# Edge placement done inside the coupled sweep of a graph network, with cell targets kept in DRAM

### What does this kernel compute?

```python
edge_index = jnp.stack([src, dst])
x = _layernorm(x + _L0_gnn_ref(x, edge_index, edge_attr_4, edge_attr_32, ...))           # weighted edges
x = _layernorm(x + _L1_gnn_ref(x, edge_index, edge_weight1, edge_attr_3, edge_attr_5, W))  # coupled edges
x = _layernorm(x + _L2_gnn_ref(x, edge_index, W1, b1, W2, b2))                             # two convolutions
x = _layernorm(x + _L3_gnn_ref(x, edge_index, edge_attr_4, edge_attr_8, ...))            # weighted edges

# coupled: outer products of the harmonics of an edge with the features of its source, mixed by W
base = jnp.einsum('ijk,ei,emj->emk', CG[le, ln, lo], sh[le], feats[ln])
msg[lo] = msg[lo] + jnp.einsum('io,eik->eok', W[idx], base)
agg0 = jax.ops.segment_sum(msg[0].reshape(E, M), tgt, num_segments=N)
# a convolution
msgs = norm[:, None] * xw[row]
out = jax.ops.segment_sum(msgs, col, num_segments=n_nodes)
```

### Which lines change?

The placement stage is gone. Each round of the coupled sweep places one superblock as well: DVE computes the bins behind the product of block 1 and the ranks behind that of block 3, ScalarE (ACT) multiplies the one-hot of the ranks by source and target numbers with 50 small activations, and TensorE counts and places between its scatters. The window of a block is added two blocks later instead of four, before the product and not behind it, and five PSUM banks of windows become three. The cells of targets are stored to DRAM, each number four times, and read back by the two cell sweeps. A short stage, `count_rest`, forms what is left over for the convolutions.

```diff
-LAG = 4
+LAG = 2
+GONE = 1048576.0
...
-        cells = dram("cell_sources", [COVERED, BINS * CAP], BF16)
+        cells = dram("cell_sources", [1 + SUPERS, BINS * CAP], BF16)
+        targets = dram("cell_targets", [1 + SUPERS, P, CELL_TILES * SAME], BF16)
...
-            coupled_edges(nc, a, k, x1)
+            coupled_edges(nc, a, k, x1, cells, targets)
-            place_edges(nc, a, k, lo_row, cells, missed_row)
+            count_rest(nc, k, missed_row)
...
@@ coupled_edges, SyncE
+                def round_of(g, i, following):
+                    n = g * DEEP + DEEP
+                    sp.wait_ge(msg_ready, n + 1)
+                    fill(0, following * DEEP)
+                    sp.wait_ge(msg_ready, n + 2)
+                    fill(1, following * DEEP + 1)
+                    sp.wait_ge(step, g * STEPS + (ONCE + 1))
+                    sources(following)
+                    store_cell(i, g)
+                    sp.wait_ge(msg_ready, n + 3)
+                    fill(2, following * DEEP + 2)
+                    store_dst(i, g)
+                    for s in range(3, DEEP):
+                        sp.wait_ge(msg_ready, n + (s + 1))
+                        fill(s, following * DEEP + s)
...
@@ coupled_edges, TensorE
+                def scatter(g, s):
+                    pe.wait_ge(msg_ready, g * DEEP + (s + 1 + DEEP))
+                    for c in range(2):
+                        for t in range(TILES):
+                            mm = pe.matmul(win_ps[s][0:OCH, c * WINDOW:(c + 1) * WINDOW],
+                                           prod[s][:, t, c * OCH:(c + 1) * OCH], onehot[s][:, t, :],
+                                           start=(t == 0), stop=(t == TILES - 1))
+                    mm.then_inc(spread, 1)
+                def place(g):
+                    pe.wait_ge(at_ready, g + 1)
+                    pe.wait_ge(copied, g + 1)
+                    for t in range(STILES):
+                        mm = pe.matmul(cell_ps, in_bin[:, t, :], at[:, t, :, :].rearrange("p c r -> p (c r)"),
+                                       start=(t == 0), stop=(t == STILES - 1))
+                    mm.then_inc(placed, 1)
+                def count(g):
+                    pe.wait_ge(dst_copied, g + 2)
+                    pe.wait_ge(binned, g + 1)
+                    for t in range(STILES):
+                        mm = pe.matmul(count_ps, earlier[:, :], in_bin[:, t, :],
+                                       start=(t == 0), stop=(t == STILES - 1))
+                    mm.then_inc(ranked, 1)
+                def turn(g):
+                    pe.wait_ge(copied, g + 2)
+                    pe.wait_ge(dst_copied, g + 1)
+                    for h in range(2):
+                        mm = pe.matmul(dst_ps[h * CAP:(h + 1) * CAP, :], cell[:, 1, :], same_bin[:, h::2],
+                                       start=True, stop=True)
+                    mm.then_inc(turned, 1)
...
+                    scatter(g, 0)
+                    place(g)
+                    scatter(g, 1)
+                    turn(g)
+                    count(g)
+                    for s in range(2, DEEP):
+                        scatter(g, s)
...
@@ coupled_edges, ScalarE
+                def harmonics(g, s):
+                    act.wait_ge(loaded[s], g * 32 + 32)
+                    act.wait_ge(msg_ready, g * DEEP + s + (DEEP + 1 - BEFORE[s]))
+                    nc.scalar.activation(harm[s], sh[s][:, :, :].rearrange("p t c -> p (t c)"), ACT.Copy)\
+                      .then_inc(harm_ready, 1)
+                def copy_cell(g):
+                    act.wait_ge(placed, g + 1)
+                    act.wait_ge(cell_stored, g * 16 + 16)
+                    act.wait_ge(turned, g + 1)
+                    nc.scalar.activation(cell[:, :, :].rearrange("j c r -> j (c r)"), cell_ps, ACT.Copy)\
+                      .then_inc(copied, 1)
+                def copy_dst(g):
+                    act.wait_ge(turned, g + 2)
+                    act.wait_ge(dst_stored, g * 16 + 16)
+                    nc.scalar.activation(dst[:, :, :], dst_ps[:, :, None].broadcast_to([P, CELL_TILES, SAME]), ACT.Copy)\
+                      .then_inc(dst_copied, 1)
+                def numbers_at_rank(g):
+                    act.wait_ge(rank_ready, g + 1)
+                    dst1_flat = dst1[:, :, :].rearrange("p b t -> p (b t)")
+                    for t in range(STILES):
+                        nc.scalar.activation(at[:, t, 0, :], at_rank[:, t, :], ACT.Copy, scale=src1[:, t:t + 1])
+                        last = nc.scalar.activation(at[:, t, 1, :], at_rank[:, t, :], ACT.Copy,
+                                                    scale=dst1_flat[:, t:t + 1])
+                    last.then_inc(at_ready, 1)
...
@@ coupled_edges, VectorE
+                def bins_of_super(g):
+                    base = g * STEPS + ONCE
+                    square = [P, STILES, STILES]
+                    dve.wait_ge(src_loaded, g * 16 + 16)
+                    dve.tensor_copy(src_f[:, :], src_i[:, :]).then_inc(step, 1)
+                    dve.wait_ge(step, base + 1)
+                    dve.tensor_scalar(src_row[:, :], src_f[:, :], 1.0 / BINS, 0.5 / BINS - 0.5, ALU.mult, ALU.add)\
+                       .then_inc(step, 1)
+                    dve.wait_ge(step, base + 2)
+                    dve.tensor_scalar(src_row[:, :], src_row[:, :], ROUND, None, ALU.add).then_inc(step, 1)
+                    dve.wait_ge(step, base + 3)
+                    dve.tensor_scalar(src_row[:, :], src_row[:, :], -ROUND, None, ALU.add).then_inc(step, 1)
+                    dve.wait_ge(step, base + 4)
+                    dve.scalar_tensor_tensor(bin_of[:, :], src_row[:, :], -float(BINS), src_f[:, :], ALU.mult, ALU.add)\
+                       .then_inc(step, 1)
+                    dve.wait_ge(step, base + 5)
+                    dve.tensor_tensor(others[:, :, :], later[:, :, :], bin_of[:, None, :].broadcast_to(square), ALU.add)\
+                       .then_inc(step, 1)
+                    dve.wait_ge(step, base + 6)
+                    dve.tensor_tensor(twins[:, :, :], others[:, :, :], bin_of[:, :, None].broadcast_to(square),
+                                      ALU.is_equal).then_inc(step, 1)
+                    dve.wait_ge(placed, g + 1)
+                    dve.tensor_tensor(
+                        in_bin[:, :, :], k["from0"][:, None, 0:BINS].broadcast_to([P, STILES, BINS]),
+                        bin_of[:, :, None].broadcast_to([P, STILES, BINS]), ALU.is_equal).then_inc(binned, 1)
+                    dve.wait_ge(step, base + 7)
+                    dve.tensor_reduce(same[:, :], twins[:, :, :], AX, ALU.add).then_inc(step, 1)
+                def ranks_of_super(g, i):
+                    base = g * STEPS + ONCE
+                    tiles = [P, STILES, CAP]
+                    dve.wait_ge(ranked, g + 1)
+                    dve.tensor_tensor(picked[:, :, :], in_bin[:, :, :],
+                                      count_ps[:, None, :].broadcast_to([P, STILES, BINS]), ALU.mult).then_inc(step, 1)
+                    dve.tensor_tensor(dst1[:, :, :], k["local"][:, bass.ds(i * SUPER, SUPER), :],
+                                      k["shift"][:, bass.ds(i, 1), :].rearrange("p o b -> p (o b)")[:, :, None]
+                                      .broadcast_to([P, SUPER, TILES]), ALU.add).then_inc(step, 1)
+                    dve.tensor_scalar(src1[:, :], src_row[:, :], 1.0, None, ALU.add).then_inc(step, 1)
+                    dve.wait_ge(step, base + 10)
+                    dve.tensor_reduce(ahead[:, :], picked[:, :, :], AX, ALU.add).then_inc(step, 1)
+                    dve.tensor_tensor(far[:, :], dst1[:, :, :].rearrange("p b t -> p (b t)"),
+                                      k["widths"][:, bass.ds(i, 1)].broadcast_to([P, STILES]), ALU.is_gt).then_inc(step, 1)
+                    dve.wait_ge(step, base + 12)
+                    dve.tensor_tensor(rank[:, :], ahead[:, :], same[:, :], ALU.add).then_inc(step, 1)
+                    dve.wait_ge(step, base + 14)
+                    dve.scalar_tensor_tensor(rank[:, :], far[:, :], FAR, rank[:, :], ALU.mult, ALU.add).then_inc(step, 1)
+                    dve.wait_ge(step, base + 15)
+                    dve.tensor_tensor(at_rank[:, :, :], k["from0"][:, None, 0:CAP].broadcast_to(tiles),
+                                      rank[:, :, None].broadcast_to(tiles), ALU.is_equal).then_inc(rank_ready, 1)
+                    dve.tensor_scalar(k["covered"][:, bass.ds(i, 1), :].rearrange("p o t -> p (o t)"), rank[:, :],
+                                      float(CAP), -GONE, ALU.is_lt, ALU.mult).then_inc(step, 1)
...
-                            x, h = rows[s], harm[:, 0:TILES * HARM].rearrange("p (t c) -> p t c", t=TILES)
+                            x, h = rows[s], harm[s].rearrange("p (t c) -> p t c", t=TILES)
+                            if s == 0:
+                                bases = win.bases(i * DEEP, DEEP)
```

(106 more changed lines are left out.)

326 lines of the change are left out of this document (94 added, 232 removed).

### Where does the old version spend its time?

How to read it: one execution, slowest core, us unless ns; L and a number is a source line. 1 busy time by engine, 2 the same in 40 slices (tenths; PEclk the granted TensorE clock), 3 DMA queues, 4 the chain that set the end, 5 groups by cost and what they waited for, 6 DMA issues and landing times. The chain is left out here.

```text
span 20998.8 us, 301980 instructions
## 1 busy us (share of the span) xinstructions
PE 14583.6 (69%) x89978; PEld 10656.4 (51%) x89978; DVE 12710.5 (61%) x24247; ACT 3493.7 (17%) x6708; POOL 9596.2 (46%) x9764
## 2 busy tenths in 40 slices
PE   6777777777655555555543335988978888778888
PEld 4554545545555555555542224766744444444445
DVE  6666666666422222222259997866966666666665
ACT  1111111111100000000010002746621111111112
POOL 5555555555355555555522221000045555555553
PEclk7777777777555555555555555988978888888887
DMA  1111111111100000000000001635510000000000
GB/s 29 21 21 21 21 20 20 21 21 21 15 13 13 13 13 13 13 13 13 13 11 1 1 1 68 216 109 193 192 19 13 13 13 13 13 13 14 13 14 12
DMA packets 998115, 678.77 MB, mean 32 GB/s; under 512 B 744824, under 2 KB 913445, under 8 KB 997510
## 3 DMA queue, kind: packets, MB, share of 16 engines
q1 hardware_dynamic: 693856, 521.06, 8.6%
q0 software_dynamic: 304160, 156.34, 5.2%
HBM read 666.83 MB, written 9.59 MB: 32 GB/s over the span
## 5 line engine op out<-in xcount | busy, mean ns | idle before, releaser
L537 PE MATMUL weighted_weights_ps<-weighted_w_out,weighted_hidden 128*128 128x256 f32 x12600 | 4464.3, 487 | 6.3 <-DVE weighted_to_s L662 4.1
L748 PE MATMUL coupled_win<-coupled_onehot,coupled_prod 128*125 128x64 f32 x12500 | 2791.7, 400 | 2289.5 <-issue 2239.6
L367 POOL DMA_INDIRECT weighted_rows<-x_after_convolved,weighted_idx x3140 | 3042.5, 969 | 2489.4 <-DMA weighted_sh<-in_sh 1553.7
L367 POOL DMA_INDIRECT weighted_rows<-in_x,weighted_idx x3140 | 3021.1, 962 | 2397.9 <-DMA weighted_sh<-in_sh 1477.1
L733 POOL DMA_INDIRECT coupled_rows<-x_after_weighted,coupled_idx x3125 | 2948.2, 943 | 2292.9 <-DMA coupled_sh<-in_sh 1378.2
L748 PEld LDWEIGHTS coupled_win<-coupled_onehot,coupled_prod 128*125 128x125 f32 x12500 | 2757.0, 325 | 2324.2 <-issue 2274.0
L537 PEld LDWEIGHTS weighted_weights_ps<-weighted_w_out,weighted_hidden 128*128 128x128 f32 x12600 | 2627.5, 231 | 2245.9 <-issue 1945.9
L527 PE MATMUL weighted_hid_ps<-weighted_feat,weighted_w_in 32*64 32x320 f32 (+1 forms) x3786 | 1757.5, 550 | 1337.2 <-ACT weighted_hidden L586 815.2
L780 DVE TENSOR_TENSOR acc<-acc,coupled_win 125x128 f32 x629 | 178.6, 284 | 3740.7 <-remote 3227.9
L570 PEld LDWEIGHTS weighted_win_ps<-weighted_onehot,weighted_prod 128*128 128x128 f32 x12560 | 1936.4, 225 | 120.6
L657 DVE TENSOR_TENSOR weighted_v_v<-weighted_weights_ps,weighted_scaled 128x320 f32<-128x320 f32 x3768 | 1956.1, 573 | 0.0
(11 more groups left out here) (214 smaller groups left out, 16856.2 us busy)
## 6 DMA issues: line engine op xcount, KB each, us to landing
cells_src<-cell_sources SPq DMA_DIRECT2D x496, 800.0 KB
weighted_feat<-in_ef SPq DMA_DIRECT2D x635, 80.0 KB
weighted_rows<-in_x,weighted_idx POOLq DMA_INDIRECT x3140
weighted_rows<-x_after_convolved,weighted_idx POOLq DMA_INDIRECT x3140
coupled_rows<-x_after_weighted,coupled_idx POOLq DMA_INDIRECT x3125
weighted_idx<-in_src_blocks SPq DMA_DIRECT2D x1264, 2.5 KB
weighted_sh<-in_sh SPq DMA_DIRECT2D x1264, 10.0 KB
coupled_sh<-in_sh SPq DMA_DIRECT2D x630, 22.5 KB
```

Source lines behind the costliest of these rows:

```text
L367: pool.indirect_dma_start(rows[s][:, t, :], None, table, bass.IndirectOffsetOnAxis(ap=idx[s][:, t:t + 1].bitcast(U32), axis=0))\
L537: mm = pe.matmul(banks[bank][:, t * WPATHS:(t + 1) * WPATHS], hidden[slot][:, t * P:(t + 1) * P], w_out[:, :], start=True, stop=True)
L748: mm = pe.matmul(win_ps[s][0:OCH, c * WINDOW:(c + 1) * WINDOW], prod[s][:, t, c * OCH:(c + 1) * OCH], onehot[s][:, t, :], start=(t == 0), ...
```

### How fast was the old version?

| | us |
|---|---|
| median of three runs | 20981.05 |
| profiled execution, its own time | 21000.6 |
| its span | 20998.8 |
| PE busy | 14583.6 (69%) |
| DVE busy | 12710.5 (61%) |
| ACT busy | 3493.7 (17%) |
| POOL busy | 9596.2 (46%) |

### What happened to the run time?

The kernel now needs 7.9% less time.

The changed kernel takes 19313.57 us, the median of four runs (19230.97 to 19420.26), against 20987.49 us of the kernel before (20918.07 to 21030.91). That is 1674 us less. The ratio, the mean over the four pairs of runs, is 0.9208, with a 95% interval of 0.9156 to 0.9261. Its profiled execution has a span of 19327.9 us.

A forecast was written before the change was run, and what follows sets the result against it. The prediction took PE to set the coupled sweep's order, with DVE not the bound by itself. From 20981 us it took 2080 for the placement, added 1240 for longer rounds and 20 for the small stage: 20160, predicted as 20150 us, between 19300 and 20950.

The forecast's parts named there:

- The sign: Whole kernel: faster by over 0.5% with chance 0.82, within 0.5% 0.04, slower 0.14.
- the sum's largest uncertain term: Coupled sweep: rounds grow from 41.4 to 51.3 us, 1240 us more in all.
- The placement stage goes: Placement behind the sweep: 16.8 us for each of 124 superblocks, about 2080 us, disappears; DVE sets its pace.
- Small terms: Small stage counting the rest: about 20 us more; fetching targets in the two cell sweeps: about nothing.
- A round becomes 51.3 us: Coupled sweep: 41.4 us plus 5.4 us of PE work plus 4.5 us of PE idle, 1240 us more in all.
- The step in it: Coupled sweep: PE sets the order with DVE idle; two blocks take PE about 15 us, the others 3 to 4.
- The forecast's 9.9 us a round: Coupled sweep: the placement adds 5.4 us of PE work and 4.5 us of PE idle to each round.
- Ranks forecast to be free: Coupled sweep, after the fourth product: DVE's ranks are hidden behind PE's long blocks and should cost nothing.
- The faster case: Coupled sweep: if PE's long blocks go, a round falls to about 44 us and the kernel to 19250 us.
- The slower case: Coupled sweep: 0.7 us each for 52 placement matmuls too, 36 us more per round, 4500 us, kernel 23400 us.
- the main sum: Whole kernel: 20981 - 2080 + 1240 + 20 = 20160 us.

### Why the prediction came out right in sign and low in size

- **The forecast and the time.** It said 20150 us, range 19300 to 20950, faster. Measured were 19313.57 us: in the range, 14 us from its edge, and the gain of 1674 us is twice the 837 us forecast from the 20987.49 us of the kernel before. The sign rests on a stage that really went; that the time fell inside the range is luck, as the sum's largest uncertain term was wrong in its mechanism and nearly three times too large.
- **The placement stage goes: about 2080 us.** Right: the profiles show 2117 us.
- **Small terms.** `count_rest` was put at 20 us and takes 21 us; reading targets back in the cell sweeps was put at nothing, and the convolutions take 7 us less.
- **A round becomes 51.3 us: 41.4, plus 5.4 of PE work, plus 4.5 of PE idle behind the bins; 1240 us in all.** This is the term that failed. Measured were 3.4 us a round more, 429 us. (The 41.4 us were read over 5180 us, 140 us more than the sweep itself; the sweep alone gives 40.3 us.) The step in it was that PE sets the order of the sweep, because DVE stands idle for PE and two of five blocks take 15 us. With one gather of five issued in the kernel before and zeros for the other rows (one run), the same PE loop ran a round in 21.0 us, 100% busy, at the same clock. PE was not the bound but the one held up: a round is a train of 25 gathers on GpSimd, 31 us, during whose second half PE runs at a third of its pace or less, and a pause of 10 us until a message frees a slot. What PE, DVE and ACT do beside the train is hidden, unless it makes the gathers themselves longer. The forecast's 9.9 us a round is about what the placement costs where no train hides it: with one gather of five in both kernels the rounds took 21.0 and 30.4 us, 9.4 us apart.
- **Ranks forecast to be free.** They were in part. Doing 2.75 us of them twice, a product with one input in PSUM, left the ratio at 0.9223 against 0.9208. But their one-hot lengthens gathers, as the next point shows.
- **What the 429 us are.** Nearly all of it stands on GpSimd. The groups of its gathers in the two sweeps, first before, then changed (busy, mean ns of one, idle time before and what ended it):

```profile
...
L733 POOL DMA_INDIRECT coupled_rows<-x_after_weighted,coupled_idx x3102 | 2926.6, 943 | 2091.4 <-DMA coupled_sh<-in_sh 1183.4 <-issue 906.4 <-DMA coupled_idx<-in_src_blocks 1.6
...
```

```profile
...
L822 POOL DMA_INDIRECT coupled_rows<-x_after_weighted,coupled_idx x3100 | 3244.3, 1047 | 2199.1 <-DMA coupled_sh<-in_sh 1288.1 <-issue 908.9 <-DMA coupled_idx<-in_src_blocks 2.1
...
```

  The gathers take 318 us more, and the waits for a free, loaded slot 105 us more. Leaving the placement's work out of the changed sweep gave a ratio of 0.908: the work costs some 270 us, and the shorter lag with the new order and the stores the rest, some 160 us. Without that work the gathers took 2925.5 us and the waits for a slot 1368 us: what the work costs is the longer gathers, and the longer waits come with the rest of the change. A wait does grow where more work is put into the pause: 2.76 us more of DVE beside the bins there cost 475 us.

  The timeline of the changed kernel shows which DVE work lengthens them:

```profile
...
6957.94 2.75 DVE L990 TENSOR_TENSOR u<-u,coupled_place 128x2500 bf16<-128x2500 bf16 x1
...
6959.22 0.95 POOL L822 DMA_INDIRECT coupled_rows<-x_after_weighted,coupled_idx  x1 [13.07 <-DMA coupled_sh<-in_sh]
...
6960.81 2.76 DVE L997 TENSOR_REDUCE coupled_ahead<-u 128x25 f32<-128x2500 bf16 x1
6961.73 0.95 POOL L822 DMA_INDIRECT coupled_rows<-x_after_weighted,coupled_idx  x1 [0.30 <-issue]
...
6964.05 1.83 DVE L1005 TENSOR_TENSOR coupled_at_rank<-from,coupled_rank 128x1600 bf16<-128x1600 bf16 x1
6964.23 2.47 POOL L822 DMA_INDIRECT coupled_rows<-x_after_weighted,coupled_idx  x1 [0.31 <-issue]
...
```

  Beside a product with one input in PSUM (6957.94 to 6960.69) or a reduction (from 6960.81) a gather takes 0.95 us. The one that starts 0.2 us into the one-hot of the ranks, whose two inputs lie in SBUF, takes 2.47 us and ends 0.8 us behind it. The Trainium skill's page "SBUF — State Buffer", section "Who interferes with whom", has it that a DVE instruction with two SBUF inputs contends with a GpSimd instruction that reads SBUF. The trace agrees for some of these instructions only. Counted over the changed sweep, the one-hot of the ranks lengthened 124 gathers by some 170 us in all, that of the bins (where it fell beside a train) 54 by some 110 us, and the comparison of pairs 57 by some 30 us. In the kernel before, 641 of 3125 gathers ran mostly beside fp32 products and one-hots of DVE that have both inputs in SBUF too, and none took over 0.96 us (min/median/max in ns):

```profile
...
L733 POOL DMA_INDIRECT coupled_rows<-x_after_weighted,coupled_idx x3125: 938/944/961, 5615.5 to 10660.9; - x196
...
```

  Two inputs in SBUF are thus not enough for it; what sets the instructions that lengthen a gather apart was not isolated. The measurement decides.
- **The faster case.** The prediction named it: "if those long blocks go, the round falls to about 44 us and the time to 19250 us". The round is 43.8 us and the time 19314 us, but for another reason: the slow stretches did not go, the placement went into them. Nor did the prediction work the 44 us out: with one gather of five, where the slow stretches do go, the changed round took 30.4 us.
- **The slower case, the slow pace holding for the 52 placement matmuls too (36 us a round).** Some of the placing matmuls do run on the 0.7 us grid, yet inside the train or in the 4.3 us behind it, where PE is held up anyway. (The 23400 us of that case leave out the 4.5 us of PE idle time a round and the 20 us of the main sum.)
- **Instruction loading as a cause.** The Trainium skill's page "Runtime: NRT & Kernel Launch", section "Instruction fetch mechanics", says that a taken branch whose target lies outside the small window held forces a fetch before work goes on. PE's slow records did lie about the loop's branch. But the page of the profile counts 69 packets in the instruction queue for the whole run before, and with one gather of five the same loop, branch included, had no slow record: the rule does not explain this stretch.

The main cause of the outcome: the placement was a stage of 2117 us in which DVE was busy 97% of the time and nothing hid it, and the sweep had rounds of 40.3 us set by GpSimd's gathers, with DVE busy in 26% of them, ACT in 3% and PE held up for half; put there, it costs 429 us instead of 2117 us, 318 us of it as longer gathers. Why a train of gathers slows PE, SyncE and the semaphores between engines was not isolated.

### To carry to other kernels

Work moved into a loop is priced by where in the period it lands, not by the busy sum: find what ends each pause of the engine that streams (here GpSimd's wait for a slot), count what lies in it and what makes the stream itself longer, and put the rest beside the stream. An engine that others wait for is not thereby the bound; ask what it needs when its neighbour is quiet. Read from the trace which DVE instructions lengthen the gathers that GpSimd issues beside them (here one-hots with bf16 output, not the fp32 products), and keep those out of the stream.

### What was not expected of the hardware?

- During a long train of indirect gathers (25, one every 1.25 us) PE went from 0.21 us to multiples of 0.7 us per record, 12 to 13.5 us after the train's start, and recovered 4.2 to 4.4 us after its end, in nine of ten of the 125 rounds. SyncE's next issue took 3.8 us in place of 0.5 us in such a stretch. With 5 gathers a round, issued singly, it never happened.
- In that run the granted clock stayed at 0.50 (1.2 GHz) over the whole sweep of 2625 us, with PE busy in 100% of it.
- A gather of 0.94 us on GpSimd took 2.47 us beside a DVE one-hot of 1600 bf16 elements with two SBUF inputs, and 3.46 us at most in the changed kernel. Beside fp32 products with two SBUF inputs none took over 0.96 us in the kernel before.
